# Every engine's call order written out, y = x + p in place, one chain for batches 2 and 3, matmuls over 32 rows, the last 12 tiles copied out of PSUM by ScalarE

### What is the reference?

```python
# x (4, 1024, 1024), cond (4, 1024), Wk, Wo (1024, 1024), all f32
block_repr = x.reshape(B, 8, 128, H).sum(axis=2)
keys = einsum('bnh,kh->bnk', block_repr, Wk)
keys = keys / sqrt(mean(keys * keys, -1) + EPS) * rms_weight
attn = softmax(einsum('bnh,h->bn', keys, cond[1]))
attended = einsum('bn,bnh->bh', attn, block_repr)
p = attended @ Wo.T                      # one row for each batch
y = x + p
out = x + (y - mean(y)) / sqrt(var(y) + EPS) * gamma + beta
```

### Which lines change?

- GpSimd adds p to x in place (X becomes y) and does so for tiles 4 to 31; VectorE does tiles 0 to 3 from PSUM (`head_add`). The chain's columns now give beta - p instead of p, since the product is taken of y.
- Statistics groups 1, 2, 4 and 6 move from GpSimd to VectorE; 0, 3, 5 and 7 stay.
- Batches 2 and 3 share one chain (`CHAINS`): their sums go into one set of rows, and keys, values and softmax are done once for both.
- A and C matmuls contract over 32 rows each, not 96 with zeroed rows, and the extra matmul in `stat_rows` goes.
- From tile 20 (`LATE`) A goes into one of three slots, psB, psA, psC; VectorE multiplies in PSUM, TensorE accumulates C onto the product in the same slot, and ScalarE copies the result into X (`evac`).
- The softmax row is scaled by a tensor_tensor with a broadcast inverse, not a tensor_scalar with the inverse as scalar.
- The order of calls of every engine is a written list. Batch 1's p is made and copied in two halves.

The diff is cut to its core.

```diff
-        ROW_STEPS = 16
+        HEAD = 4
+        LATE = 20
         STAT_STEPS = 10
-
-
-
-
-
-        START = {1: -10, 2: 4, 3: 20}
-        TE = dict(sums_t=-1, keys=1, values=6, rows=8, sums=8, attn=11, p_rows=12, c_rows=17)
-        VE = dict(rt_copy=-1, score=6, row_a=7, row_b=8, row_c=9, col_a=10, col_b=15, rc_copy=18)
-        R_AT = {1: 0, 2: 4, 3: 13}
-        KK_AT = {1: 3, 2: 10, 3: 18}
-        RMS_AT = {1: 3, 2: 11, 3: 20}
-        EXP_AT = {1: 3, 2: 13, 3: 20}
-        P_AT = {1: 6, 2: 14, 3: 22}
-        NO_SUM, TWO_SUMS = (0, 4), (8, 8)
+        CHAINS = ((0,), (1,), (2, 3))
+        ROW_BASE = (0, 16, 32)
+        AROW_DONE = (9, 9, 11)
+        COL_A_DONE = (11, 11, 15)
+        COL_B_DONE = (16, 32, 53, 58)
...
-            with sp.Fori(0, B * NT // 2 - 1) as i:
+            with sp.Fori(0, min(LATE, B * NT - 2) // 2) as i:
                 sp.wait_ge(final_done, 2 * i + 2)
                 sp.dma_start(out_dram[:, bass.ds(2 * i, 2), :],
                              X[:, bass.ds(2 * i * H, 2 * H)].rearrange("p (n h) -> p n h", h=H)).then_inc(stored, 16)
...
+            for t in range(LATE, B * NT - 2, 2):
+                sp.wait_ge(evac_done, t + 2 - LATE)
+                sp.dma_start(out_dram[:, t:t + 2, :],
+                             X[:, t * H:(t + 2) * H].rearrange("p (n h) -> p n h", h=H)).then_inc(stored, 16)
...
             def add_p(t):
-                if t >= 2:
-                    pool.wait_ge(sq_done, t - 1)
-                pool.tensor_tensor(x2[:, t % 2, :], X[:, t * H:(t + 1) * H],
-                                   Pb[:, (t // NT % 2) * H:(t // NT % 2 + 1) * H], ALU.add).then_inc(x2_done, 1)
+                pool.wait_ge(p_ready, t // NT + 1)
+                pool.wait_ge(rowsum_done, t + 1)
+                pool.tensor_tensor(X[:, t * H:(t + 1) * H], X[:, t * H:(t + 1) * H],
+                                   Pb[:, (t // NT % 2) * H:(t // NT % 2 + 1) * H], ALU.add).then_inc(y_done, 1)
...
-            for t in range(B * NT):
-                if t % NT == 0:
-                    pool.wait_ge(p_ready, t // NT + 1)
-                add_p(t)
-                if t == G - 1:
-                    stats(0)
-                if t > G and t % G == 0:
-                    stats(t // G - 1)
-            stats(B * NT // G - 1)
+            add_p(4)
+            add_p(5)
+            add_p(6)
+            stats(0)
+            add_p(7)
+            add_p(8)
...
+            add_p(14)
+            add_p(15)
+            stats(3)
+            add_p(16)
...
+            add_p(24)
+            stats(5)
+            add_p(25)
...
+            add_p(31)
+            stats(7)
...
+            def p_copy_half(b, h):
+                act.wait_ge(pb_psum, 2 * b + h + 1)
+                if h:
+                    act.wait_ge(pt_psum, b + 1)
+                act.activation(Pb[:, bass.ds((b % 2) * H + h * HALF, HALF)], psB[:, HALF:H], ACT.Copy,
+                               accum_out=sumP[:, 4 * b + h:4 * b + h + 1]).then_inc(p_ready if h else p_half_copied, 1)
...
             def square(b, j):
-                act.wait_ge(x2_done, b * NT + j + 1)
-                act.activation(x2[:, j % 2, :], x2[:, j % 2, :], ACT.Square,
-                               bias=negmu[:, bass.ds(b * NT + j, 1)],
-                               accum_out=sqs[:, bass.ds(b * NT + j, 1)]).then_inc(sq_done, 1)
...
+            def evac(t):
+                act.wait_ge(c_ready, t + 1)
+                act.activation(x_tile(*divmod(t, NT)), late_slots[(t - LATE) % 3][:, :], ACT.Copy).then_inc(evac_done, 1)
...
+            square(3, 4)
+            first_rstd(3, 0)
+            evac(20)
+            square(3, 5)
+            square(3, 6)
+            square(3, 7)
+            evac(21)
+            first_rstd(3, 1)
+            evac(22)
+            evac(23)
...
-                done(dve.reciprocal(sc[7][:, 1:2], sc[7][:, 0:1]))
-                after(8)
-                dst = arow.rearrange("o (q u i) -> o q u i", q=4, u=2)[:, :, :, 0:4]
-                src = view8(sc[6]).unsqueeze(1).broadcast_to([1, 4, 2, 4])
-                done(dve.tensor_scalar(dst, src, sc[7][:, 1:2], None, ALU.mult))
...
+                done(dve.reciprocal(inv[:, 0:n], sc[7][:, 0:n]))
+                after(step)
+                for g in range(n):
+                    dst = arow[g].rearrange("o (q u i) -> o q u i", q=4, u=2)[:, :, :, 4 * g:4 * g + 4]
+                    src = by_batch(sc[6], n)[:, g, :, :].unsqueeze(1).broadcast_to([1, 4, 2, 4])
+                    by = inv[:, g:g + 1].unsqueeze(2).unsqueeze(3).broadcast_to([1, 4, 2, 4])
+                    done(dve.tensor_tensor(dst, src, by, ALU.mult))
...
+            def head_add(j):
+                dve.wait_ge(p_ready, 1)
+                dve.wait_ge(rowsum_done, j + 1)
+                dve.tensor_tensor(x_tile(0, j), x_tile(0, j), psA[:, :], ALU.add).then_inc(y0_done, 1)
+
+            def mult(t):
+                x_t = x_tile(*divmod(t, NT))
+                dve.wait_ge(a_ready, t + 1)
+                if t < LATE:
+                    dve.tensor_tensor(x_t, x_t, psA[:, :], ALU.mult).then_inc(mult_done, 1)
+                else:
+                    slot = late_slots[(t - LATE) % 3]
+                    dve.tensor_tensor(slot[:, :], x_t, slot[:, :], ALU.mult).then_inc(mult_done, 1)
...
+            def stats(g):
+
+                at = slice(g * G, (g + 1) * G)
+                done = lambda ins: ins.then_inc(stat_step, 1)
+                after = lambda n: dve.wait_ge(stat_step, STAT_STEPS * g + n)
+                dve.wait_ge(r0_step, 2 * (g + 1))
+                if g:
+                    after(0)
+                    dve.wait_ge(lt_psum, g)
...
+            def add(t):
+                x_t = x_tile(*divmod(t, NT))
+                dve.wait_ge(c_ready, t + 1)
+                dve.wait_ge(mult_done, t + 1)
+                dve.tensor_tensor(x_t, x_t, psC[:, :], ALU.add).then_inc(final_done, 1)
...
             col_b(0)
+            head_add(0)
+            head_add(1)
+            head_add(2)
+            head_add(3)
             rt_copy(1)
             rc_copy(0)
             score(1)
-
-            def chain_steps(place):
-                for c in range(1, B):
-                    k = place - START[c]
-                    if k == VE["rt_copy"] and c > 1:
-                        rt_copy(c)
-                    if k == VE["score"] and c > 1:
-                        score(c)
-                    if k == VE["row_a"]:
-                        row_a(c)
-                    if k == VE["row_b"]:
-                        row_b(c)
-                    if k == VE["row_c"]:
-                        row_c(c)
-                    if k == VE["col_a"]:
-                        col_a(c)
-                    if k == VE["col_b"]:
-                        col_b(c)
-                    if k == VE["rc_copy"]:
-                        rc_copy(c, place // 2)
-
-            for place in range(START[1], 0):
-                chain_steps(place)
             lt_copy(0, 0)
-            for t in range(B * NT):
-                b, j = divmod(t, NT)
-                mult(b, j)
-                if t % G == G - 1 and t + 1 < B * NT:
-                    lt_copy(*divmod((t + 1) // G, NG))
-                chain_steps(2 * t)
-                if t:
-                    add(*divmod(t - 1, NT))
-                chain_steps(2 * t + 1)
-            add(B - 1, NT - 1)
+            row_a(1)
+            row_b(1)
+            row_c(1)
+            col_a(1)
+            mult(0)
+            add(0)
+            mult(1)
+            col_b(1, 0)
+            add(1)
+            mult(2)
+            stats(1)
+            add(2)
...
+            mult(19)
+            mult(20)
+            add(19)
+            stats(6)
+            mult(21)
+            rc_copy(3)
+            lt_copy(3, 0)
+            mult(22)
+            mult(23)
+            mult(24)
...
+                c = min(b, 2)
+                i = part + 4 * (b - c)
...
-                lo = C_AT[1 - b % 2]
-                last = mm(ps6[lo:lo + KR, 0:G * P // 2], ROWS[0:KR, 0:KR], ROWS[0:KR, 0:G * P // 2], start=True, stop=True)
                 last.then_inc(lt_psum, 1)
 
-            def outer(b, j, ps, at, ready, freed):
-                t = b * NT + j
-                pe.wait_ge(lt_ready, NG * b + j // G + 1)
-                if t:
-                    pe.wait_ge(freed, t)
+            def outer(t, ps, lo, at, ready, **group):
+                j = t % NT
                 for f in range(2):
-                    last = mm(ps[:, f * HALF:(f + 1) * HALF], LT[:, j // G, (j % G) * P:(j % G + 1) * P],
-                              ROWS[0:K3, at + f * HALF:at + (f + 1) * HALF], start=True, stop=True)
+                    last = mm(ps[:, f * HALF:(f + 1) * HALF], LT[lo:lo + KR, j // G, (j % G) * P:(j % G + 1) * P],
+                              ROWS[lo:lo + KR, at + f * HALF:at + (f + 1) * HALF], **group)
                 last.then_inc(ready, 1)
 
```

(300 more changed lines are left out.)

496 lines of the change are left out of this document (309 added, 187 removed).

### What does the profiler show before the change?

One profiled execution on the slowest core, in us unless ns is written; L12 is line 12 of the kernel. 1 busy time (PEld: TensorE's weight loads), 2 busy tenths in 40 slices (PEclk: granted clock), 3 DMA queues, 4 the chain that ended last, 5 costly groups with the idle time before them and its releaser, 6 DMA issues.

```text
span 175.3 us, 3353 instructions
## 1 busy us (share of the span) xinstructions
PE 145.1 (83%) x1249; PEld 63.1 (36%) x1249; DVE 114.7 (65%) x191; ACT 101.1 (58%) x209; POOL 95.6 (55%) x134
## 2 busy tenths in 40 slices
PE   3896998998989796999999799973979588878860
PEld 1233897986335422442323442421413001111100
DVE  0340745473220466677959899989489899998972
ACT  2094864445789369999695987968081562510000
POOL 7200000000496798899896589989079989740000
PEclk9999999999699997599999789996555555555555
DMA  3999999999999970060614235516032554345556
GB/s 151 407 417 413 409 407 409 408 410 405 406 409 405 408 306 2 4 241 0 239 78 165 103 140 239 201 44 239 0 147 112 222 210 199 152 196 203 239 225 253
DMA packets 10831, 42.17 MB, mean 241 GB/s; under 512 B 552, under 2 KB 576, under 8 KB 10816
## 3 DMA queue, kind: packets, MB, share of 16 engines
q1 hardware_dynamic: 10816, 41.96, 60.0%
HBM read 25.18 MB, written 16.78 MB: 239 GB/s over the span
## 4 chain that ended last, share of the span: by engine, by line
POOL 30%; PE 26%; DMA 11%; ACT 10%; issue 10%; DVE 6%; SPq 4%; POOLq 0%; DVEq 0%; ACTq 0%
POOL x L279 23%; DMA X<-in_L_cond_Wo_dram 11%; PE psB L692 8%; PE psC L761 5%; DVE X L597 5%; PE psB L673 4%; ACT x L385 4%; SPq L224 3%; ACT rowjunk L337 2%; PE psA L782 2%; PE psC L782 2%; ACT Pb L371 1%; PE psA L761 1%; PE ps L749 1%; PE psA L727 1%
## 5 line engine op out<-in xcount | busy, mean ns | idle before, releaser
L279 POOL TENSOR_TENSOR x<-X,Pb 128x1024 f32<-128x1024 f32 x32 | 74.9, 2368 | 49.3 <-ACT Pb L371 49.3
L385 ACT ACTIVATE x<-x,negmu 128x1024 f32<-128x1024 f32 x32 | 36.6, 1144 | 16.3 <-POOL x L279 16.0
L597 DVE TENSOR_TENSOR X<-X,psC 128x1024 f32<-128x1024 f32 x32 | 39.0, 1218 | 8.8 <-PE psC L761 7.9
L592 DVE TENSOR_TENSOR X<-X,psA 128x1024 f32<-128x1024 f32 x32 | 38.9, 1215 | 2.6 <-PE psA L761 2.5
L337 ACT ACTIVATE rowjunk<-X 128x1024 bf16<-128x1024 f32 x32 | 33.6, 1050 | 7.5 <-DMA X<-in_x_dram 7.2
L761 PE MATMUL psC<-ROWS,LT 96*128 96x512 bf16 x64 | 27.8, 529 | 9.9 <-DVE X L597 9.9
L761 PE MATMUL psA<-ROWS,LT 96*128 96x512 bf16 x64 | 26.9, 515 | 2.4 <-DVE LT L588 0.8
L673 PE MATMUL psB<-X,ones 128*32 128x512 f32 x128 | 17.0, 646 | 1.6 <-DMA X<-in_x_dram 1.6
L692 PE MATMUL psB<-WkT,rT 128*32 128x256 f32 (+1 forms) x320 | 17.2, 352 | 0.0
L692 PE MATMUL psB<-WoT,rT 128*32 128x256 f32 (+1 forms) x320 | 16.3, 339 | 0.0
L761 PEld LDWEIGHTS psC<-ROWS,LT 96*128 96x128 bf16 x64 | 4.7, 109 | 28.3 <-issue 27.9
(11 more groups left out here) (115 smaller groups left out, 143.3 us busy)
## 6 DMA issues: line engine op xcount, KB each, us to landing
X<-in_x_dram SPq DMA_DIRECT2D x8, 2048.0 KB, 23.5
out_dram<-X SPq DMA_DIRECT2D x15, 1024.0 KB, 4.0
X<-in_L_cond_Wk_dram SPq DMA_DIRECT2D x4, 1024.0 KB, 16.2
X<-in_L_cond_Wo_dram SPq DMA_DIRECT2D x4, 1024.0 KB, 20.2
out_dram<-X SPq DMA_DIRECT2D x2, 512.0 KB, 2.8
x<-in_L_cond_ln_gamma_dram SPq DMA_DIRECT2D x1, 4.0 KB
x<-in_L_cond_ln_beta_dram SPq DMA_DIRECT2D x1, 4.0 KB
x<-in_cond_dram SPq DMA_DIRECT2D x1, 4.0 KB
```

The source lines that it names most:

```text
L279: pool.tensor_tensor(x2[:, t % 2, :], X[:, t * H:(t + 1) * H], Pb[:, (t // NT % 2) * H:(t // NT % 2 + 1) * H], ALU.add).then_inc(x2_done, 1)
L385: act.activation(x2[:, j % 2, :], x2[:, j % 2, :], ACT.Square, bias=negmu[:, bass.ds(b * NT + j, 1)], accum_out=sqs[:, bass.ds(b * NT + j, ...
L592: dve.tensor_tensor(x_tile(b, j), x_tile(b, j), psA[:, :], ALU.mult).then_inc(mult_done, 1)
L597: dve.tensor_tensor(x_tile(b, j), x_tile(b, j), psC[:, :], ALU.add).then_inc(final_done, 1)
```

### How long did it take before?

| | |
|---|---|
| time, median of 3 | 176.79 us (176.47 to 176.86) |
| profiled execution: time, span | 177.01 us, 175.3 us |
| moved by DMA | 42.17 MB, mean 241 GB/s |

### Did it help?

New time over old: 0.932, so faster.

| | time, median | ratio to before |
|---|---|---|
| before | 176.69 us (176.47 to 176.86, 4 runs) | |
| changed | 164.92 us (164.16 to 167.4, 4 runs) | 0.932 (0.9275 to 0.9365) |

Beside the later experiments the changed kernel gave 0.937 (0.930 to 0.943). Its executions differ more than those of before: 164.2 to 170.5 us over eight, where before lies within 1 us; the profiled one took 167.4 us, span 165.7 us, and is one of the longer. A ratio here goes by the executions without profile, less those over 1.5% above the fastest of the same kernel. The forecast was 162.5 us, 154 to 170.

A forecast was written before the change was run, and what follows sets the result against it. VectorE was taken to bound, with about 86 us left from about 64 us on, ending near 150 us; TensorE's tail adds some 7, the last copy and store 4, span near 161, time 1.5 later: 162.5 us, range 154 to 170.

The forecast's parts named there:

- VectorE does 96 us from 62 us on and will do 86.: VectorE, said to bound after the change: about 96 us of work from 62 us on becomes about 86, ending near 150 us.
- the tail: Last 12 tiles: TensorE at half clock takes 25 us where VectorE needs only 15, adding some 7 us.
- the statistics on VectorE: Four statistics groups come in to VectorE, adding about 11 us to its work.
- The 1.4 us row operations of two chains: VectorE's row operations of two chains go, about 4 us less work.
- GpSimd loses 20 us and leaves the path.: GpSimd goes from 32 adds and 8 statistics groups to 28 and 4, 20 us less, and VectorE then bounds.
- TensorE needs 2.05 us a tile in the last 12, 25 us in all, which adds some 7 us.: Last 12 tiles: product and addend share a slot, 2.05 us a tile at half clock, 25 us against VectorE's 15.
- The last copy and the store take 4 us.: At the end of the kernel, the last ScalarE copy and the store add 4 us.
- The rival of the prediction: Batch 2 waits for batch 3's sums, GpSimd and VectorE stall some 15 us, near 178 us; slower given 0.05.

### Why was the prediction right on the time, and where its steps missed?

**The outcome.** The kernel went from 176.7 to 164.9 us (ratio 0.932). The main cause is that one VectorE pass over each of the last 12 tiles was taken over by ScalarE: with VectorE making those 12 adds again and all else as changed, the ratio to before was 0.994, so the gain was gone but for 1 us; 7.8 us of it lay in the last 12 tiles themselves. A tile at the end cost 2.42 us before (product, TensorE's C tile at half clock, add, in turn) and 1.63 us after (tiles 24 to 30, 146.00 to 155.75 us). But the copies alone don't give it. In the kernel before, with the last eight tiles copied by ScalarE, the ratio was 0.983, and VectorE waited 2.66 us for the last statistics. The other condition is that these come sooner, and it has two parts, each tested by taking it back in the changed kernel: with all eight statistics groups on GpSimd the ratio was 0.973, and with batch 3's projection copied at 124.6 us and not at 114.3 (before: 126.8) 0.968. Putting the eight copies and the division of the statistics into the kernel before, with its four chains, gave 0.989: there the four groups made VectorE late again, and the sooner statistics were worth nothing. So the gains don't add up: each of the three parts is worth 6 to 11 us with the others present, and the copies alone brought 3 us. Not taken back one by one were the shared chain itself, the addition in place, the head adds and the new form of the softmax scaling; 4.0 of the 9.6 us between the two spans lie ahead of tile 19's final add, and no run says how they divide.

**"VectorE does 96 us from 62 us on and will do 86."** The direction was right, both sizes were not. VectorE, said to end near 150 us without the tail, ended its last product at 158.1: its waits were longer than the 7 us that the forecast added for the tail. The busy times of the stretches before add up to 92.0 us, and 78.9 us were measured after. The saving was 13 us instead of 10. The term that was mis-sized is the statistics on VectorE: put at 11 us from GpSimd's 2.7 us a group, they take 2.1 us a group there (72.66 to 74.74 us for the first), 8 us in all, of which 7 count as busy. (The 1.4 us row operations of two chains, put at 4 us, make 2.8; 4.2 is the sum of three.)

**"GpSimd loses 20 us and leaves the path."** The work fell by 17.6 us (95.6 to 78.0 busy), but its last group ended only 8.8 us sooner (156.9 to 148.1), and the chain of waits still ran through its adds until 142.6 us. The freed time stood mostly in front of a wait: 9.6 us for batch 1's projection, 7.3 us for ScalarE's squares ahead of group 3, 3.7 us for batch 2's projection. This is the step that failed. Work taken off an engine shortens the path only behind the last wait that stays. Here that was the wait for batch 2's projection: GpSimd's first add with it came at 98.2 us before and at 102.7 after, so even later (99.6 in the kernel with batch 3's projection late, whose calls are the same up to there). From there to the end of the last group 58.7 us became 45.4. Five statistics groups there became two (4 and 6 went to VectorE, 3 now stands ahead of that add), about 8 us, and the 5.1 us of waiting for batch 3's projection went. Two orders then led from GpSimd to the end: the last statistics, and ScalarE's copy of tile 21. That copy could have run at 141.7 us and started at 143.81, since it stood behind the square of tile 31, which waited for GpSimd's add.

**"TensorE needs 2.05 us a tile in the last 12, 25 us in all, which adds some 7 us."** By its own terms (25 us, where VectorE needs 15) it adds 10, and the forecast would have been 165.5 us. From the product of tile 20 to the end of the last copy 25.4 us passed, but the way there was another. The first four tiles took 11.2 us, with the wait for that copy among them; the next six took 9.75 us, 1.63 us a tile at the same half clock. The C matmuls of one tile and the A matmuls of another run side by side:

```profile
147.38 0.58 PE L1052 MATMUL psA<-ROWS,LT 32*128 32x512 bf16 x1
147.50 0.58 PE L1052 MATMUL psB<-ROWS,LT 32*128 32x512 bf16 x1
147.76 0.63 PE L1052 MATMUL psA<-ROWS,LT 32*128 32x512 bf16 x1
147.88 0.63 PE L1052 MATMUL psB<-ROWS,LT 32*128 32x512 bf16 x1
```

Four matmuls in 1.13 us, where two alone take 1.02. The prediction had not priced the 32-row blocks at all. With 96 rows the kernel took about 168.0 us, 3 us more. These 3 us were not lost in the last six tiles, which went at 1.34 us there, as TensorE's granted clock had risen to 0.92; VectorE had waited for C tiles before (1.94 us at one, near 110 us) and was 4.1 us later at tile 19's final add than in the changed kernel's profile. What the overlap itself is worth stays open. The Trainium skill, "TensorE: Matmul & The Clock Gate", section "Why this matters for your kernels", says that matmuls over few rows, placed at different groups of 32 partitions, run concurrently; the trace agrees, with these four.

**"The last copy and the store take 4 us."** They took 6.5: the copy started at 159.24 us and the span ended at 165.7. Behind the last operation 5.4 us passed, before 3.1. The last five slices move 330, 339, 272, 407 and 174 GB/s, before 196 to 253, so faster tiles bring the stores closer together. That the stores' queue is what holds the end back was read from this and not tested.

The errors went both ways: VectorE's load and TensorE's pairs came out better, GpSimd's waits and the stores worse. The time was 2.4 us over the forecast, inside the range. That it came so near is partly luck: VectorE was busy 7 us less than the 86 forecast, and from about 64 us to its last product it spent 15 us beyond its busy time, where the sum had 7. The rival of the prediction (batch 2 held up by batch 3's sums, 178 us) named a real effect: batch 2's first add did come later, by 4.5 us in the profiled execution, but not by 15.

### What carries over to other kernels?

When two engines set the pace in turn, take work off both or expect little: the copies alone brought 3 us of 12, and a part taken back cost 6 to 11. Work moved onto the engine that was just relieved can undo the relief (0.989 with both, 0.983 with the copies alone). Price the work removed behind the last wait that stays, not by the busy column. For tiles that are finished in PSUM, let the engine that is idle at the end copy them out, and place each copy in the order in which its input comes: the copy of tile 21, behind the square of tile 31, began 2.1 us after it could have, and in the kernel before the copy of tile 24 ahead of that square held up the last statistics (0.999 against 0.989 without that). The Trainium skill, "TensorEngine Tiling (Array Packing)", section "PSUM Bottleneck", advises ScalarE and VectorE together for emptying PSUM; the 0.994 without ScalarE's share agrees.

### What did the runs show of the hardware that was not expected?

**A 1x32 operation that took 2.33 us.** The scaling of the softmax row, before (tensor_scalar, SBUF only) and after (tensor_tensor, one input in PSUM); durations in ns, min/median/max:

```profile
L551 DVE TENSOR_SCALAR ROWS<-ROWS x4: 240/926/2334, 40.9 to 118.2; 1x32 f32<-1x32 f32 x4
```

```profile
L707 DVE TENSOR_TENSOR ROWS<-ROWS,ps x4: 186/194/195, 38.2 to 94.9; 1x32 f32<-1x32 f32 x4
```

The 0.24 us one ran before GpSimd's first add; the three of 0.53 to 2.33 us ran while GpSimd was adding, and the longest ended at 120.57 us, within 0.1 us of the end of GpSimd's second add of a row of three begun at 115.87 us (2.33 us each). In the kernel before with copies and statistics moved, the last one found GpSimd idle and took 0.24 us again (at 121.34 us). The new form took 0.19 us each time, but GpSimd was idle at all four, so these traces don't show what the form itself saves. The Trainium skill, "SBUF — State Buffer", section "Who interferes with whom", says that a VectorE operation in a mode with two ports and a GpSimd operation exclude each other for a whole instruction, and that one with at most one SBUF input outside these modes doesn't contend. The times agree with the first, 2.33 us beside an add of 2.33 and 0.24 without one, though the trace doesn't show the mode; they agree with the second in the 32 products of the kernel before, with one input in SBUF and one in PSUM, which took 1.20 to 1.22 us each beside GpSimd's adds and without them. No run changed the scaling alone.

**The clock as a source of spread.** The changed kernel's executions differ by up to 6 us, those of before by under 1. In the two profiles of it 2.8 of the 3.0 us between the spans are there by the product of tile 3 (78.20 and 81.02 us); from 62 to 80 us the granted clock was 0.91 in the one and 0.62 in the other. The sums of batch 3 stand in this stretch ahead of the shared chain, twice 16 f32 matmuls: 3.13 and 1.92 us in the one, 3.64 and 3.64 in the other, which is 2.2 of the 2.8. From 46 to 62 us TensorE was busy 15.1 us of 16 at 0.91 in the one and 14.3 us at 1.00 in the other, so what makes it fall earlier in one execution stays open.
